# A four-layer graph network: norms from sums that VectorE hands out and squares on ScalarE, tiles in rising order of rows, and a later, row-paced fetch of own rows

## The diff under test

For layers 1 and 2 the instruction that makes the new x also hands out its sum over the 512 features. VectorE turns it into minus the mean; ScalarE squares x minus the mean and accumulates; VectorE goes on from that sum. `bn_stats` and `bn_aggr` stay for layer 0 alone. The inverse root has seven instructions in place of eight, for all layers. The tiles go in rising order of rows: 24 down to 4, then 0, 1, 2, 3, 25. The own rows of layer 0 start at step 14, and as many are fetched per step as the share of the rows gathered since calls for. Nine more pairs are added on VectorE in layer 1 (34 in place of 25). On VectorE's list the norm's steps come between weighings from the second row on.

```diff
--- before.py
+++ after.py
@@ -33,13 +33,13 @@
 TILES_WITH = [26, 25, 21, 16, 11, 7, 4, 2, 1, 1, 1, 1, 1, 1, 1]
 SLOTS = [sum(t < n for n in TILES_WITH) for t in range(NT)]
 TOTAL = sum(SLOTS)
-ORDER = [24, 23, 22] + [t for pair in zip([1, 2, 3, 0, 4, 5, 6, 7, 8, 9], [21, 20, 19, 18, 17, 16, 15, 14, 13, 12]) for t in pair] + [10, 11, 25]
+ORDER = list(range(24, 3, -1)) + [0, 1, 2, 3, 25]
 FIRST = [sum(SLOTS[t] for t in ORDER[:s]) for s in range(NT + 1)]
 NS = 32
-FIRST_XV = 10
+FIRST_XV = 14
 NX = 5
 
-PAIRS = {1: 0, 2: 0, 3: 0, 4: 1, 5: 1, 6: 2, 7: 2, 8: 2, 15: 4}
+PAIRS = {1: 0, 2: 0, 3: 0, 4: 1, 5: 2, 6: 2, 7: 3, 8: 3, 15: 6}
 
 
 def units(l, t):
@@ -385,7 +385,7 @@
     hsum, mrow, fl, LONE = take(4), take(ROW), take(5), take(NT - 1)
     small = [take(20) for _ in range(2)]
     HH = [take(D) for _ in range(2)]
-    H = HH[0]
+    H, SQ = HH
     HT = [take(D, ("p (k i) -> p k i", dict(k=4))) for _ in range(2)]
     WO = [take(WIDE) for _ in range(2)]
 
@@ -436,7 +436,8 @@
     NORMS = {2: 0, 4: 1, 10: 2}
     BASE, BEFORE = places()
 
-    XV_AFTER = [max(s, FIRST_XV + (s + 1) // 2) for s in range(NT)]
+    XV_AFTER = [next(r for r in range(max(s, FIRST_XV), NT) if r == NT - 1
+                     or NT * (FIRST[r + 1] - FIRST[FIRST_XV]) >= (s - 2) * (TOTAL - FIRST[FIRST_XV])) for s in range(NT)]
     STEP_OF_LAST = ORDER.index(NT - 1)
     SETUP = dict(ident=2, xpad=3, mark=9, eight=10, start=11, id=13, upper=15, mrow=20, ones=21, we=22, ones16=23, classes=24, line=25,
                  sm=26, cap=26 + len(set(SLOTS)))
@@ -936,6 +937,12 @@
                 wait_row_free(l, s)
             node_h(WO[s % 2] if l == 2 else H, ORDER[s], m, small[m % 2][:, 8:9], small[m % 2][:, 9:10])
 
+        def squares(l, s):
+
+            m = (l + 1) * NT + s
+            e.wait_ge(S["centred"], (l - 1) * NT + s + 1)
+            e.activation(SQ, X[:, ORDER[s], :], ACT.Square, bias=small[m % 2][:, 6:7], accum_out=small[m % 2][:, 7:8]).then_inc(S["squared"], 1)
+
         def elu(s):
 
             e.wait_ge(S["summed"], units_ahead(2, s + 1))
@@ -974,6 +981,8 @@
         mean_row(0)
         for l in (1, 2):
             for r in range(NT + 6):
+                if 0 <= r - 3 < NT:
+                    squares(l, r - 3)
                 if l == 2 and 0 <= r - 2 < NT:
                     elu(r - 2)
                 if 0 <= r - 5 < NT:
@@ -1152,23 +1161,31 @@
     def vector(e):
         searched = Steps(e, S["searched"])
 
-        def rsqrt(chain, y, var, hv, t, free=None):
+        def rsqrt(chain, y, var, hv, t, free, scale=1.0):
+
 
             chain.wait()
-            chain(e.tensor_scalar(hv, var, 1e-5, -0.5, ALU.add, ALU.mult))
+            chain(e.tensor_scalar(hv, var, -0.5 / 2.25 * scale, -0.5 / 2.25 * 1e-5, ALU.mult, ALU.add))
             yield
             chain.wait()
-            if free:
-                e.wait_ge(S["h"], free)
+            e.wait_ge(S["h"], free)
             chain(e.tensor_scalar(y.bitcast(I32), hv.bitcast(I32), -0.5, GUESS, ALU.mult, ALU.add))
             yield
-            for _ in range(3):
-                chain.wait()
-                chain(e.tensor_scalar(t, hv, y, y, ALU.mult, ALU.mult))
-                yield
-                chain.wait()
-                chain(e.tensor_scalar(y, t, 1.5, y, ALU.add, ALU.mult))
-                yield
+            chain.wait()
+            chain(e.tensor_scalar(t, hv, y, y, ALU.mult, ALU.mult))
+            yield
+            chain.wait()
+            chain(e.tensor_scalar(y, t, 1.5, y, ALU.add, ALU.mult))
+            yield
+            chain.wait()
+            chain(e.tensor_scalar(t, hv, y, y, ALU.mult, ALU.mult))
+            yield
+            chain.wait()
+            chain(e.scalar_tensor_tensor(t, t, 5.0 / 3.0, t, ALU.add, ALU.mult))
+            yield
+            chain.wait()
+            chain(e.tensor_scalar(y, t, 1.25, y, ALU.add, ALU.mult))
+            yield
 
         scan_step, norm_step = (Steps(e, S[n]) for n in ("scan_step", "norm_step"))
 
@@ -1345,14 +1362,19 @@
             m = (l + 1) * NT + s
             st, x = small[m % 2], X[:, ORDER[s], :]
             e.wait_ge(S["x_new"], l * NT + s + 1)
-            ln(e.bn_stats(st[:, 0:6], x))
-            yield
+            if l:
+                e.tensor_scalar(st[:, 6:7], st[:, 0:1], -1.0 / D, None, ALU.mult).then_inc(S["centred"], 1)
+                yield
+                e.wait_ge(S["squared"], (l - 1) * NT + s + 1)
+            else:
+                ln(e.bn_stats(st[:, 0:6], x))
+                yield
+                ln.wait()
+                ln(e.bn_aggr(st[:, 6:8], st[:, 0:6]))
+                yield
+            yield from rsqrt(ln, st[:, 8:9], st[:, 7:8], st[:, 13:14], st[:, 14:15], m - 1, 1.0 / D if l else 1.0)
             ln.wait()
-            ln(e.bn_aggr(st[:, 6:8], st[:, 0:6]))
-            yield
-            yield from rsqrt(ln, st[:, 8:9], st[:, 7:8], st[:, 13:14], st[:, 14:15], m - 1)
-            ln.wait()
-            e.scalar_tensor_tensor(st[:, 9:10], st[:, 6:7], -1.0, st[:, 8:9], ALU.mult, ALU.mult).then_inc(S["ln"], 1)
+            e.scalar_tensor_tensor(st[:, 9:10], st[:, 6:7], 1.0 if l else -1.0, st[:, 8:9], ALU.mult, ALU.mult).then_inc(S["ln"], 1)
             yield
 
         def mean_h(l):
@@ -1476,10 +1498,15 @@
                     yield
 
         def finish(l, s):
-            x, num = X[:, ORDER[s], :], p_num[s % 3]
+
+            x, num, total = X[:, ORDER[s], :], p_num[s % 3], small[((l + 1) * NT + s) % 2][:, 0:1]
             e.wait_ge(S["summed"], units_ahead(l, s + 1))
+            if s >= 2:
+                e.wait_ge(S["centred"], (l - 1) * NT + s - 1)
+            elif l == 2:
+                e.wait_ge(S["centred"], NT - 1 + s)
             if l == 1:
-                e.tensor_tensor(x, x, num, ALU.add).then_inc(S["x_new"], 1)
+                e.scalar_tensor_tensor(x, num, 1.0, x, ALU.mult, ALU.add, accum_out=total).then_inc(S["x_new"], 1)
                 yield
                 return
             e.wait_ge(S["below"], s + 1)
@@ -1487,7 +1514,7 @@
             yield
             soft.wait()
             e.wait_ge(S["elu"], s + 1)
-            e.scalar_tensor_tensor(x, Y[s % 2], -1.0, x, ALU.add, ALU.add).then_inc(S["x_new"], 1)
+            e.scalar_tensor_tensor(x, Y[s % 2], -1.0, x, ALU.add, ALU.add, accum_out=total).then_inc(S["x_new"], 1)
             yield
 
         for l in (1, 2):
@@ -1504,8 +1531,8 @@
                 go(nrm)
                 go(nz)
                 for k, _ in enumerate(weigh(l, r - 1) if on else none):
-                    go(nrm, 2)
                     if k:
+                        go(nrm, 2)
                         go(sh)
                 for _ in range(12):
                     go(nrm)
```

## The computation

```python
def _layernorm(x, axis=-1, eps=1e-5):
    m = jnp.mean(x, axis=axis, keepdims=True)
    v = jnp.var(x, axis=axis, keepdims=True)
    return (x - m) / jnp.sqrt(v + eps)
# layer 0: mean of the neighbours' rows, two linear maps, ReLU
h = jnp.maximum(_layernorm(x, axis=-1), 0.0)
x = x + _L0_gnn_ref(h, adj, ...)
# layer 1: attention, 8 heads;  layer 2: attention, 4 heads, then ELU;  layer 3: attention, 1 head
h = jnp.maximum(_layernorm(x, axis=-1), 0.0)
x = x + _L1_gnn_ref(h, adj, ...)     # the same two lines for layers 2 and 3
# attention of a layer, h = x @ W by heads:
e = jax.nn.leaky_relu(f_src[:, :, None] + f_dst[:, None, :], negative_slope=alpha)
attn = jax.nn.softmax(jnp.where(adj > 0, e, NEG_INF), axis=-1)
h_prime = attn @ h
```

## Where the time went without the edit

| what | value |
|---|---|
| time, median of 3 executions | 1153.71 us (1152.76 to 1157.63) |
| the profiled execution: its own time, its span | 1156.59 us, 1154.9 us |
| granted TensorE clock, mean of the span | 0.899 of full speed |
| busy: PE, DVE, ACT, POOL | 878.8, 856.7, 397.1, 634.2 us |
| first gather of layer 0; POOL's busy time from 251 to 490 us (layer 0) | 251.5 us; 154.59 us |
| POOL's busy time from 490 to 720 (layer 1), 720 to 942 (layer 2), 942 to 1155 us (layer 3) | 123.22, 124.45, 151.24 us |
| chain of work that ended last, by engine | DVE 37%, POOL 17%, PE 15%, issue 12%, DMA 11%, ACT 6% |

### One profiled run, no edit

One profiled execution on the slowest core, in us unless ns is written; L12 is line 12 of the kernel. 1 busy time (PEld: TensorE's weight loads), 2 busy tenths in 40 slices (PEclk: granted clock), 3 DMA queues, 4 the chain that ended last, 5 costly groups with the idle time before them and its releaser, 6 DMA issues.

```text
span 1154.9 us, 11439 instructions
## 1 busy us (share of the span) xinstructions
PE 878.8 (76%) x2804; PEld 478.5 (41%) x2804; DVE 856.7 (74%) x2613; ACT 397.1 (34%) x1200; POOL 634.2 (55%) x636
## 2 busy tenths in 40 slices
PE   0989969999608888739799998486898837557675
PEld 0444434333206666516456666143453333223232
DVE  3899977923269999559799994696999936575653
ACT  3687866111104444313223333242345421001110
POOL 5004301867777766077777400777774027777773
PEclk9989989999859999969999999797989958869888
DMA  9998999848988987177877511788785137776662
GB/s 360 408 399 325 388 362 278 254 156 262 286 245 281 290 255 261 47 223 223 231 223 217 178 37 47 194 229 221 228 239 154 39 87 215 194 195 199 195 200 93
DMA packets 87600, 257.49 MB, mean 223 GB/s; under 512 B 18695, under 2 KB 22183, under 8 KB 83434
## 3 DMA queue, kind: packets, MB, share of 16 engines
q0 software_dynamic: 46896, 157.18, 47.4%
q1 hardware_dynamic: 33116, 85.89, 20.2%
q10 hardware_dynamic: 7516, 13.63, 3.3%
HBM read 209.81 MB, written 53.66 MB: 228 GB/s over the span
## 4 chain that ended last, share of the span: by engine, by line
DVE 37%; POOL 17%; PE 15%; issue 12%; DMA 11%; ACT 6%; SPq 1%; ACTq 1%; POOLq 0%; DVEq 0%
POOL arena L1111 14%; DVE arena L1463 9%; DMA arena<-T,arena 6%; PE psum L750 5%; DVE arena L1167 4%; DVE arena L1348 3%; DVE arena L1401 3%; DMA T<-arena 3%; PE psum L726 3%; DVE arena L1170 3%; PE psum L627 3%; POOL LIST L1099 2%; ACT arena L886 2%; DVE arena L1373 2%; DMA arena<-in_adj 2%
## 5 line engine op out<-in xcount | busy, mean ns | idle before, releaser
L1111 POOL DMA_INDIRECT arena<-T,arena x476 | 496.2, 1042 | 318.2 <-DMA T<-arena 165.9
L750 PE MATMUL psum<-arena,misc 128*128 128x512 f32 x426 | 224.8, 645 | 55.8 <-DVE arena L1463 46.5
L726 PE MATMUL psum<-arena 128*128 128x264 f32 (+1 forms) x832 | 211.0, 397 | 16.0 <-ACT arena L845 16.0
L726 PEld LDWEIGHTS psum<-arena 128*128 128x128 f32 (+1 forms) x832 | 158.4, 194 | 84.2 <-ACT arena L845 32.5
L649 PE MATMUL psum<-misc,arena 128*128 128x128 f32 (+1 forms) x520 | 88.1, 296 | 131.3 <-ACT arena L829 76.6
L1463 DVE TENSOR_TENSOR arena<-arena 128x512 f32<-128x512 f32 x238 | 161.1, 689 | 1.8
L649 PEld LDWEIGHTS psum<-misc,arena 128*128 128x128 f32 (+1 forms) x520 | 65.3, 151 | 178.3 <-ACT arena L829 92.5
L750 PEld LDWEIGHTS psum<-arena,misc 128*128 128x128 f32 x426 | 79.0, 203 | 136.6 <-issue 78.4
L798 PE MATMUL psum<-arena 128*128 128x512 f32 (+1 forms) x208 | 116.3, 711 | 19.2 <-ACT arena L842 19.2
L829 ACT ACTIVATE arena<-arena 128x512 f32<-128x512 f32 x104 | 84.3, 811 | 114.7 <-DVE arena L1355 92.3
L1269 DVE FIND_INDEX8 arena<-arena 128x8 uint32<-128x674 f16 x130 | 108.8, 854 | 0.0
(11 more groups left out here) (135 smaller groups left out, 1047.4 us busy)
## 6 DMA issues: line engine op xcount, KB each, us to landing
arena<-in_adj SPq DMA_DIRECT2D x25, 1663.5 KB, 11.9
T<-arena SPq DMA_DIRECT2D x75, 260.0 KB, 3.7
arena<-T,arena POOLq DMA_INDIRECT x476, 4.2
T<-arena ACTq DMA_DIRECT2D x25, 256.0 KB, 9.7
XV<-in_x SPq DMA_DIRECT2D x1, 6400.0 KB, 28.6
XV<-arena ACTq DMA_DIRECT2D x25, 256.0 KB, 4.1
PW<-arena POOLq DMA_DIRECT2D x5, 1024.0 KB, 28.0
arena<-in_x SPq DMA_DIRECT2D x1, 3072.0 KB, 18.8
```

The lines of the kernel that those rows point to most:

```text
L726: last = e.matmul(p_wh[0:n, a, :], ht[:, k, 0:n], WL[l][:, k, a, :], start=k == 0, stop=k == 3)
L750: e.matmul(p_num[s % 3].rearrange("p (a o) -> p a o", a=2), ident, halves(GB[:, BASE[l, s] + of[n][0], :])[:, :, 0:HALF], start=n == 0, st ...
L1111: e.indirect_dma_start(GB[:, BASE[l, s] + k, 0:ROW], None, dr["T"][l], bass.IndirectOffsetOnAxis(ap=(IDP if l else IDX)[:, t, k:k + 1], ax ...
```

## A guess before measuring

VectorE was taken to set the pace in the middle of layers 0 and 2, sharing it with TensorE in layer 1. Layers 2, 1 and 0 gave 1153.7 - 13 - 5 - 2 = about 1134 us, range 1112 to 1155.

## On the chip

The kernel now needs 2.6% less time.

The kernel after takes 1126.41 us (median of 8, 1121.79 to 1128.3) against 1156.46 us (median of 8, 1152.76 to 1157.75): the ratio is 0.9741, 95% interval 0.9723 to 0.9759, 30 us faster. The profiled execution has a span of 1125.1 us.

What follows compares the result with a forecast made beforehand.

Steps and rivals of the forecast that it cites:

- One small instruction comes and one goes, which cancel in layers 1 and 2, and one fewer in layer 0 is worth about 4 us: VectorE's norm: one small instruction added and one dropped cancel in layers 1 and 2; layer 0 drops one, about 4 us.
- 0.85 us per tile is spared in layers 1 and 2 (22 us a layer), of which 5 and 13 us are kept: VectorE in layers 1 and 2 loses a 512-feature pass (673 ns) and aggregation (178 ns) per tile; 5 and 13 us gained.
- The rising order parts TensorE's tiles (few rows) from VectorE's (many rows), and only 5 of 16 us are kept in layer 1: Layer 1: TensorE stays nearly as long, its bound tiles lie apart from VectorE's, so about 5 of 16 us are kept.
- Layer 0: 2 of the 4 us are spent again on more additions: Layer 0: about 4 us less on VectorE, partly spent on more additions after the own rows begin; 2 us gained.
- Layer 3: nothing: Layer 3 is gathered at GpSimd's rate, whose count stays the same, so no gain.
- Nine more pairs cost VectorE 6 us and free TensorE of up to 12 us: Layer 1: nine pairs cost VectorE 9 x 689 ns = 6 us and spare TensorE at most 9 x 2 x 645 ns = 12 us.
- The rival, about 1165 us through ScalarE's round trip and the ring: ScalarE's round trip paces small tiles, late large tiles fill the 32-row ring, stopping gathers; about 1165 us, chance of slower 0.12.

## Afterwards

### Why the prediction was right in its sum and wrong in most of its terms

The forecast was 1134 us, with 1112 to 1155 as the range; 1126.4 us was measured. Direction and size hold. By layers it said 2, 5, 13 and 0 us; the profiled executions show 3.6, 17.0 and 14.3 us gained in layers 0, 1 and 2 and 3.7 us lost in layer 3. The sum came right in part by luck: the shorter root and the order were each worth more than ten microseconds that the forecast did not have, and the order and the nine pairs had prices that it did not have.

The main cause of the outcome is that VectorE, which paces the middle of layers 0 to 2, has a shorter list of work: the new norm (the sum handed out with x, the squares on ScalarE, the shorter root), alone on the kernel before, makes the ratio 0.9803, three quarters of the gain (1134.3 against 1158.9 us). Most of that is the shorter root: it alone makes the ratio 0.9857. The sum handed out with x and the squares on ScalarE added about 6 us to it in the old order of tiles; what they are worth in the rising order was not measured apart from the root. The second cause is the order, above all that the 15-row tile comes late: moving that one tile on top of the new norm, with the 25 pairs of before in layer 1, brings the ratio to 0.9748, and the whole order with the new own rows to 0.9678. The nine further pairs of rows added on VectorE in layer 1 then make it 0.9741, the ratio of the whole change.

- **One small instruction comes and one goes, which cancel in layers 1 and 2, and one fewer in layer 0 is worth about 4 us.** This term was far too small. The shorter inverse root alone brings the ratio to 0.9857, over half of the whole gain, and 9.8 us of it in layer 0. Small instructions on one column are not equal: those that read two per-partition scalars take 270 ns, one 211 ns, none 150 to 160 ns, so the change takes 270 + 211 - 160 = 0.32 us from each of 78 norms, 8.3 us a layer. In layer 0 VectorE was busy 165.5 us before and 156.0 us with the shorter root, and the layer became 9.8 us shorter: there the spared time is gained in full. In layers 1 and 2 it was spared as well, but the layers became only 4.4 and 1.8 us shorter, and the wait for the 15-row tile in layer 2 grew from 8.6 to 13.9 us.
- **0.85 us per tile is spared in layers 1 and 2 (22 us a layer), of which 5 and 13 us are kept.** The amount came out, by luck in its parts: VectorE's busy time fell by 21.2 us in layer 1 with the new norm alone, but 8.0 us of that are the root, which the forecast let cancel, and the exchanged passes gave 13.2 us and not 22. Besides the small instruction of 130 ns there is now a read of the accumulator of 83 ns per tile, which had no price. The new norm alone then gained 6.5 us in layer 1, near the forecast, and 6.2 us in layer 2, half of it. The wait for ScalarE's squares came as forecast (6.0 us in layer 1, 12.1 us in layer 2), the wait for exp beside it (8.6 us in layer 1), and the wait for the 15-row tile grew from 6.9 to 9.7 us in layer 1 and from 8.6 to 11.7 us in layer 2: a faster VectorE reaches it earlier, and its rows come at GpSimd's rate.
- **The rising order parts TensorE's tiles (few rows) from VectorE's (many rows), and only 5 of 16 us are kept in layer 1.** Wrong step: no such loss shows, and the order is where layer 1 found its 12 further us. On top of the new norm, with the 25 pairs kept, rising order and own rows take 13.2 us from layer 1 and 14.3 us from layer 2. GpSimd issues a row every 1.26 us at best, and the 15-row tile is 19 us of that. In the 10th place VectorE waits 9.7 and 11.7 us for it in layers 1 and 2; in the 22nd it waits 0 and 4.1 us. Moving it alone gave 7.7 and 6.4 us. What the fully rising order adds to that, 5.5 and 7.9 us with the 25 pairs, comes beside shorter waits on the 8-row tile (4.0 and 6.0 us, against 0 and 0.7 us), and was not taken apart further. Norm and order help each other: the new norm gained 6.5 us in layer 1 in the old order and 14.4 us in the new.
- **Layer 0: 2 of the 4 us are spent again on more additions.** The order's price there was three to four times that, and it comes with a wait. The late 15-row tile makes VectorE wait where the norms are already running (12.05 us, ending at 409 us of the kernel after; before, 19.66 us, ending at 325 us, when they had not begun), and layer 0 loses 6.4 us of the 10.5 us when only that tile is moved, 8.9 us with the whole order and the new own rows. How much of this is the wait itself was not taken apart: all waits of VectorE for gathered rows in layer 0 grew by 3.7 us when the tile was moved.
- **Layer 3: nothing.** It is 3.7 us longer. From its first to its last gather nothing changed (182.1 and 181.5 us); from the last gather to the end it went from 30.1 to 34.4 us, where a 7-row tile is now blended after its rows land, before the last three products. With only the 15-row tile late, and a small tile at the end as before, that stretch is 32.6 us, so the large tiles before the last one count as well.
- **Nine more pairs cost VectorE 6 us and free TensorE of up to 12 us.** They cost: with the 25 pairs back the kernel has the ratio 0.9678 instead of 0.9741. Layer 1 is 2.7 us shorter without them, so TensorE's room was worth nothing there; that VectorE was the tighter one is likely, but layer 0, whose instructions are the same in both kernels, differs by 2.0 us between these two traces. About 5 us are the last store of layer 2, which landed 7.1 to 7.4 us after its start in each of the three kernels with 34 pairs and 2.0 us in each of the six with 25, though the pairs are made in layer 1 alone. An instruction load falls into that window in those three and in none of the six; that it is the cause stays open.
- **The rival, about 1165 us through ScalarE's round trip and the ring.** Its wait is there, 16 us for the squares in two layers, but it only takes back a part of what is spared. Its price does not come out of its own condition either: a microsecond a tile in three layers is 78 us, against at most 48 us that the forecast has spared, which would give about 1184 us.

A check of the prices: the Trainium skill, "VectorE: DVE Perf Modes", section "The TRN2 errata", gives a 32-bit tensor_tensor of N columns (N + 151) / 0.96 ns, 691 ns for 512; the trace has 689 ns. For one column the same figure gives an estimate of 158 ns, nearly all of it fixed; the traces have 150 to 160 ns for the one-column instructions of the root and the norm's shift without a per-partition scalar.

### What to carry to other kernels

Price a chain of one-column instructions by the measured duration of each form, not by their number, and multiply by how often it runs on the engine that sets the pace. Before giving the consumer less work, look at what it already waits for: if one unit of work needs a long burst from a slower producer, put it where the producer has a lead, and look what the same order does to the other stages that share it. Compare the same stage across kernels that have one part of the change each: here the order, on top of the new norm, took 13.2 and 14.3 us from layers 1 and 2 and put 8.9 and 4.9 us on layers 0 and 3.

### What the runs showed of the hardware that was not expected

- On VectorE a per-partition scalar operand costs about 60 ns each, in one-column instructions (150 to 160, 211, 270 ns for none, one, two) as in 512-column SCALAR_TENSOR_TENSOR (688 ns with none, 748 ns with one).
- A store's landing time at the same point of the program was 2.0 us in six kernels and 7.1 to 7.4 us in three, read from one trace of each. An instruction load lies in the same window in those three alone. In each of the three the last packet is over about 5 us before the store's completion count lands. The cause was not found.
